# Token attention by pairs of heads: 64-row score tiles, and one maximum and one exponential over two PSUM banks

**Profile.** One profiled execution on the slowest core, in us unless ns is written; L12 is line 12 of the kernel. 1 busy time (PEld: TensorE's weight loads), 2 busy tenths in 40 slices (PEclk: granted clock), 3 DMA queues, 4 the chain that ended last, 5 costly groups with the idle time before them and its releaser, 6 DMA issues.

```text
span 908.2 us, 19345 instructions
## 1 busy us (share of the span) xinstructions
PE 799.7 (88%) x7208; PEld 573.3 (63%) x7208; DVE 663.2 (73%) x2460; ACT 538.1 (59%) x1206; POOL 209.2 (23%) x533
## 2 busy tenths in 40 slices
PE   1589899989999999899699989898899999989986
PEld 1357566666668886566455666666657888756653
DVE  5696969879676767747779588987868676676573
ACT  2387787868633335534668778786873423654464
POOL 6212223222312211102401222213232121110220
PEclk9999999999999999899899999999999999979969
DMA  6000000000000000000000000000000000000000
GB/s 201 3 1 2 1 1 2 1 1 2 1 2 2 2 1 1 1 2 1 4 4 8 1 2 1 2 1 2 1 2 2 2 2 1 1 1 1 1 1 12
DMA packets 3551, 6.41 MB, mean 7 GB/s; under 512 B 2777, under 2 KB 2921, under 8 KB 3201
## 3 DMA queue, kind: packets, MB, share of 16 engines
q1 hardware_dynamic: 2946, 4.67, 1.7%
q0 software_dynamic: 512, 0.53, 0.3%
HBM read 4.59 MB, written 0.52 MB: 6 GB/s over the span
## 4 chain that ended last, share of the span: by engine, by line
PE 57%; DVE 22%; ACT 12%; issue 4%; POOL 2%; DVEq 0%; ACTq 0%; POOLq 0%
PE both L591 6%; DVE nm L1214 5%; PE both L531 4%; ACT pr L951 4%; PE both L566 4%; PE both L785 4%; PE both L816 3%; PE both L540 3%; PE both L615 3%; PE both L524 3%; PE both L580 3%; PE both L681 2%; PE both L695 2%; ACT rT L939 2%; PE both L846 2%
## 5 line engine op out<-in xcount | busy, mean ns | idle before, releaser
L1214 DVE TENSOR_REDUCE nm<-both 128x2 f32<-128x512 f32 x256 | 168.0, 681 | 22.9 <-PE both L566 22.2
L951 ACT ACTIVATE pr<-both 128x512 f32<-128x512 f32 x256 | 142.5, 610 | 10.6 <-PE both L580 9.3
L566 PE MATMUL both<-rT 128*128 128x256 bf16 x512 | 93.7, 279 | 13.6 <-DVE nm L1214 5.7
L580 PE MATMUL both<-rT 128*128 128x256 bf16 x512 | 91.4, 274 | 10.1 <-ACT pr L951 6.6
L1457 POOL TENSOR_SCALAR var<-mv 128x2 f32<-128x2 f32 x104 | 23.0, 221 | 319.5 <-DVE mv L1126 187.2
L1458 POOL TENSOR_TENSOR rstd<-var,minus_half 128x2 f32<-128x2 f32 x120 | 84.7, 707 | 9.4
L531 PE MATMUL both<-resident,hT 128*128 128x64 f32 (+3 forms) x416 | 76.7, 308 | 6.0 <-ACT hT L917 4.8
L531 PEld LDWEIGHTS both<-resident,hT 128*128 128x128 f32 x416 | 62.8, 204 | 18.4 <-ACT hT L917 7.3
L917 ACT COPY hT<-both 64x256 f32<-64x256 f32 x120 | 44.0, 372 | 48.6 <-PE both L524 47.7
L566 PEld LDWEIGHTS both<-rT 128*128 128x128 bf16 x512 | 41.9, 100 | 47.1 <-DVE nm L1214 20.0
L939 ACT COPY rT<-both 64x1024 bf16<-64x1024 bf16 x64 | 64.3, 1005 | 10.1 <-PE both L540 8.9
(11 more groups left out here) (243 smaller groups left out, 2066.9 us busy)
## 6 DMA issues: line engine op xcount, KB each, us to landing
resident<-packed SPq DMA_DIRECT2D x1, 2728.0 KB
resident<-packed SPq DMA_DIRECT2D x1, 621.6 KB
pr<-packed SPq DMA_DIRECT2D x1, 512.0 KB
out<-s SPq DMA_DIRECT2D x8, 64.0 KB, 1.7
tokens<-table,ids POOLq DMA_INDIRECT x16
rT<-nmT SPq DMA_DIRECT2D x16, 4.0 KB
rT<-nmT SPq DMA_DIRECT2D x8, 1.0 KB
pr<-packed SPq DMA_DIRECT2D x1, 102.0 KB
```

The costliest lines, as they stand in the source:

```text
L566: last = pe.matmul(by_turns[n % 2][:, t * S:(t + 1) * S], qTa[c][:, n // 2, t * P:(t + 1) * P], kT[c][:, n // 2, n % 2, :], start=True, st ...
L580: last = pe.matmul(by_turns[n % 2][:, t * S:(t + 1) * S], kT[c][:, n // 2, n % 2, t * P:(t + 1) * P], qTb[c][:, n // 2, :], start=True, st ...
L951: eng.activation(pr[c][:, n, :], by_turns[n % 2][:], ACT.Exp, scale=TOK_HD ** -0.5).then_inc(sig["exp"][c], 1)
L1214: dve.tensor_reduce(nm[c][:].rearrange("p (t h) -> p t h", t=TILES)[:, :, n], by_turns[n % 2][:].rearrange("p (t s) -> p t s", t=TILES), X ...
```

**Old kernel.**

| what | before |
|---|---|
| time, median of 3 runs | 910.35 us (909.39 to 911.7) |
| the profiled execution, time | 910.14 us |
| the profiled execution, span | 908.2 us |
| granted TensorE clock, mean | 0.968 of full speed |
| PE (TensorE) busy | 799.7 us, 88% |
| PEld (weight loads) busy | 573.3 us, 63% |
| DVE (VectorE) busy | 663.2 us, 73% |
| ACT (ScalarE) busy | 538.1 us, 59% |
| POOL (GpSimd) busy | 209.2 us, 23% |
| chain that ended last, by engine | PE 57%, DVE 22%, ACT 12%, issue 4%, POOL 2% |
| busy between 100 and 150 us, in the token layers | PE 46.65, PEld 32.85, DVE 41.20, ACT 40.52, POOL 12.42 us |
| busy between 250 and 300 us, in the causal attention | PE 47.79, PEld 38.45, DVE 33.60, ACT 18.19, POOL 9.47 us |

**Reference program.**

```python
h = emb[x] + _POS_ENC[:L][None, :, :]          # (8, 256, 64)
for l in range(4):
    q = jnp.einsum('bsd,hdk->bhsk', h, wq[l])  # 8 heads of 8
    k = jnp.einsum('bsd,hdk->bhsk', h, wk[l])
    v = jnp.einsum('bsd,hdk->bhsk', h, wv[l])
    scores = jnp.einsum('bhsk,bhtk->bhst', q, k) * scale
    w = jax.nn.softmax(scores, axis=-1)
    att = jnp.einsum('bhst,bhtk->bhsk', w, v)
    att = att.transpose(0, 2, 1, 3).reshape(B, L, D_MODEL)
    att = att @ wo[l] + bo[l]
    h = _layernorm(h + att, gamma[l], beta[l])
    ffn = jax.nn.relu(h @ w1[l] + b1[l]) @ w2[l] + b2[l]
    h = _layernorm(h + ffn, gamma[l], beta[l])
```

**Change tried.**

- `kT` holds the keys of a pair once, on 128 partitions, with no zeros; its memset and one of two copies go.
- A score matmul contracts over the 64 rows of its head, at row position 0 or 64; the two heads of a pair go to the two banks, and one signal is given for the pair.
- One maximum and one exponential cover both banks of a pair, 128x1024, in place of two of 128x512.
- The values of all 8 heads are issued in one turn, after the last exponential.
- The tables of turns are written anew, with fewer turns where there are fewer steps.

```diff
--- before.py
+++ after.py
@@ -177,7 +177,7 @@
     [("hb", TOK_LAYERS), ("ss", 2 * TILES), ("wide", GATE_BANKS + EXPERTS)],
     [("part1", 2 * TILES * TOK_LAYERS), ("parts", 1), ("gated", GATE_BANKS)],
     [("clear_a", 3), ("clear_b", CLEAR_B), ("clear_c", 1), ("silu", SILU_ROUNDS)],
-    [("clear_k", 1), ("hc", 3 * TILES)],
+    [("hc", 3 * TILES)],
     [("ob", 2 * TILES), ("t2", SILU_ROUNDS + EXPERTS)],
     [("v8", TOK_LAYERS + 1), ("logits", 2)],
     [("k_turned", TOK_LAYERS + 1), ("gT", 3)],
@@ -187,8 +187,8 @@
     [("q_turned", 2 * TOK_LAYERS + 2), ("moe", 2)],
     [("att", TOK_LAYERS + 1), ("stream", 2)],
 ]
-OWN = {"dve": 125, "exp": 42, "hT": 21, "kT": 13, "k_parts": 10, "max": 42, "mv": 26, "oT": 11, "o_turned": 7,
-       "pool": 21, "proj": 9, "qkv": 5, "rstd": 15, "scores": 84, "turned": 22, "values": 12, "stored": 16}
+OWN = {"dve": 125, "exp": 26, "hT": 21, "kT": 9, "k_parts": 10, "max": 26, "mv": 26, "oT": 11, "o_turned": 7,
+       "pool": 21, "proj": 9, "qkv": 5, "rstd": 15, "scores": 52, "turned": 22, "values": 12, "stored": 16}
 FIRST, HOLDER, EACH = {}, {}, dict(OWN)
 for group in SHARED:
     at = 0
@@ -232,62 +232,56 @@
 TURNS = {
     "PE": (
...
     "ACT": (
...
     "DVE": (
...
     "POOL": (
...
     "SP": (
...
@@ -386,7 +380,7 @@
         rT = per("rT", [P, ATT_HEADS, S])
         half_rT = [t[:].rearrange("p n s -> p (n s)").bitcast(BF16) for t in rT]
         n_kT, n_qT = PAIRS * 2 * S, PAIRS * S
-        kT = [t[:, 0:n_kT].rearrange("p (q a s) -> p q a s", q=PAIRS, a=2) for t in half_rT]
+        kT = [t[:, 0:n_qT].rearrange("p (q s) -> p q s", q=PAIRS) for t in half_rT]
         pair_rT, xT = [t[:, 0:ATT_PAIRS, :] for t in rT], [t[:, X_SLOT, :] for t in rT]
         qTa, qTb = ([t[:, a:a + n_qT].rearrange("p (q s) -> p q s", q=PAIRS) for t in half_rT]
                     for a in (n_kT, n_kT + n_qT))
@@ -514,6 +508,7 @@
             cnt = Counts(g)
             bs, bt = bank[c]
             by_turns = (bt, bs)
+            halves = [(dst, slice(D * a, D * a + D)) for a, dst in enumerate(by_turns)]
 
             def wait(name, k=1):
                 pe.wait_ge(sig[name][c], cnt(name, k))
@@ -557,42 +552,39 @@
                 turn_pairs(qn[c], bt, "q_turned")
                 yield
                 wait("qTa")
-                for n in range(TOK_HEADS):
-                    if n < 2:
-                        wait("kT")
-                    else:
-                        pe.wait_ge(sig["max"][c], cnt.now("max") + n - 1)
+                wait("kT")
+                for q in range(PAIRS):
+                    if q:
+                        wait("max")
                     for t in range(TILES):
-                        last = pe.matmul(by_turns[n % 2][:, t * S:(t + 1) * S], qTa[c][:, n // 2, t * P:(t + 1) * P],
-                                         kT[c][:, n // 2, n % 2, :], start=True, stop=True)
+                        for dst, r in halves:
+                            last = pe.matmul(dst[:, t * S:(t + 1) * S], qTa[c][r, q, t * P:(t + 1) * P], kT[c][r, q, :],
+                                             start=True, stop=True, tile_position=(r.start, 0))
                     last.then_inc(sig["scores"][c], 1)
                     yield
-                cnt("max", TOK_HEADS)
+                wait("max")
                 wait("max_split")
                 turn_pairs(qn[c], bs, "q_turned")
                 yield
-                for n in range(TOK_HEADS):
-                    if n < 2:
-                        wait("qTb")
-                    else:
-                        pe.wait_ge(sig["exp"][c], cnt.now("exp") + n - 1)
+                wait("qTb", 2)
+                for q in range(PAIRS):
+                    if q:
+                        wait("exp")
                     for t in range(TILES):
-                        last = pe.matmul(by_turns[n % 2][:, t * S:(t + 1) * S], kT[c][:, n // 2, n % 2, t * P:(t + 1) * P],
-                                         qTb[c][:, n // 2, :], start=True, stop=True)
+                        for dst, r in halves:
+                            last = pe.matmul(dst[:, t * S:(t + 1) * S], kT[c][r, q, t * P:(t + 1) * P], qTb[c][r, q, :],
+                                             start=True, stop=True, tile_position=(r.start, 0))
                     last.then_inc(sig["scores"][c], 1)
                     yield
                 wait("v8")
+                wait("exp")
                 for half in range(2):
-
-                    yield
-                    pe.wait_ge(sig["exp"][c], cnt.now("exp") + TOK_HEADS - 1 + half)
                     for t in range(TILES):
                         for j in range(4):
                             last = pe.matmul(by_turns[half][32 * j:32 * j + 32, 0:S], v8[c][:, t, 4 * half + j, :],
                                              pr[c][:, 4 * half + j, t * S:(t + 1) * S], start=(t == 0), stop=(t == 1),
                                              tile_position=(0, 32 * j), skip_group_check=True)
                     last.then_inc(sig["values"][c], 1)
-                cnt("exp", TOK_HEADS)
                 yield
                 wait("oT", 2)
                 for half in range(2):
@@ -630,7 +622,6 @@
             yield
             wait("hT", 2)
             feats = (hT[c][0:D], xT[c][D:P])
-            halves = [(dst, slice(D * a, D * a + D)) for a, dst in enumerate(by_turns)]
 
 
             for k in range(2):
@@ -932,23 +923,18 @@
                 eng.copy(v8[c][:, :, :, 0:TOK_HD], y[:, :, 2 * D:3 * D].rearrange("p t (h k) -> p t h k", k=TOK_HD)
                          ).then_inc(sig["v8"][c], 1)
                 yield
-                if l == 0:
-                    wait("clear_k")
                 wait("k_turned")
-                for a in range(2):
-                    eng.copy(kT[c][SLOT * a:SLOT * (a + 1), :, a, :],
-                             bs.bitcast(BF16)[SLOT * a:SLOT * (a + 1), :].rearrange("p (q s) -> p q s", q=PAIRS)
-                             ).then_inc(sig["kT"][c], 1)
+                eng.copy(kT[c][:].rearrange("p q s -> p (q s)"), bs.bitcast(BF16)).then_inc(sig["kT"][c], 1)
                 yield
                 wait("q_turned", 2)
                 for half in range(2):
                     eng.copy(qTb[c][:, 2 * half:2 * half + 2, :].rearrange("p q s -> p (q s)"),
                              bs.bitcast(BF16)[:, half * 2 * S:(half + 1) * 2 * S]).then_inc(sig["qTb"][c], 1)
                 yield
-                cnt("scores", TOK_HEADS)
-                for n in range(TOK_HEADS):
+                cnt("scores", PAIRS)
+                for q in range(PAIRS):
                     wait("scores")
-                    eng.activation(pr[c][:, n, :], by_turns[n % 2][:], ACT.Exp, scale=TOK_HD ** -0.5).then_inc(sig["exp"][c], 1)
+                    eng.activation(pr[c][:, 2 * q:2 * q + 2, :], both[c][:], ACT.Exp, scale=TOK_HD ** -0.5).then_inc(sig["exp"][c], 1)
                     yield
                 for half in range(2):
                     yield
@@ -1183,7 +1169,6 @@
                                   w("enc", t * D, (t + 1) * D).rearrange("p (t d) -> p t d", t=1), ALU.add
                                   ).then_inc(sig["h"][c], 1)
 
-            dve.memset(kT[c], 0.0).then_inc(sig["clear_k"][c], 1)
             yield
             wait("h", TILES)
 
@@ -1209,20 +1194,20 @@
                 wait("q_turned")
                 dve.tensor_copy(qTa[c][:].rearrange("p q s -> p (q s)"), bt.bitcast(BF16)).then_inc(sig["qTa"][c], 1)
                 yield
-                for n in range(TOK_HEADS):
+                for q in range(PAIRS):
                     wait("scores")
-                    dve.tensor_reduce(nm[c][:].rearrange("p (t h) -> p t h", t=TILES)[:, :, n],
-                                      by_turns[n % 2][:].rearrange("p (t s) -> p t s", t=TILES), X_AXIS, ALU.max, negate=True
+                    dve.tensor_reduce(nm[c][:].rearrange("p (t q a) -> p a t q", t=TILES, a=2)[:, :, :, q],
+                                      both[c][:].rearrange("p a (t s) -> p a t s", t=TILES), X_AXIS, ALU.max, negate=True
                                       ).then_inc(sig["max"][c], 1)
                     yield
 
-                wait("max", TOK_HEADS)
+                wait("max", PAIRS)
                 yield from step(dve.tensor_copy(qn[c][:, :, SPLIT_ROWS], nm[c][:]))
                 yield from step(dve.tensor_tensor(nr[c][:], nm[c][:], qn[c][:, :, SPLIT_ROWS], ALU.subtract))
                 yield from step(dve.tensor_copy(qn[c][:, :, SPLIT_ROWS + 1], nr[c][:]))
                 yield from step(dve.tensor_tensor(qn[c][:, :, SPLIT_ROWS + 2], nr[c][:], qn[c][:, :, SPLIT_ROWS + 1], ALU.subtract), "max_split")
                 cnt("q_turned")
-                cnt("scores", TOK_HEADS)
+                cnt("scores", PAIRS)
                 wait("o_turned")
                 o = bt[:].rearrange("p (n k) -> p n k", k=32)
```

(51 more changed lines are left out.)

**Outcome.** Change in run time: +0.4%.

The changed kernel takes 914.46 us (median of 6 runs, 913.8 to 916.72) beside 910.49 us for the kernel before (6 runs): a ratio of 1.004, 95% interval 1.0023 to 1.0056. It is slower by 0.4%, about 4 us, while every engine works less.

A forecast was written before the change was run, and what follows sets the result against it. It took TensorE, VectorE and ScalarE as all loaded, the last-ending chain mostly over TensorE. Savings of 32, 6, 9 and about 6 us made 53; with 13 taken off for lost overlap, it expected 870 us, range 846 to 893.

The forecast's parts named there:

- the sum: Token layers: score matmuls 32 us, exponentials 6, key copies 9 and maxima about 6 save 53 us; 13 taken off.
- The 13: Token layers: us taken off the saving because both banks are filled, then both read, 256 times, and values wait.
- The other three chains cover most of that: Token layers: other chains' work was to hide most of the lost fill-and-read overlap, leaving 13 us.
- The 53 us: Token layers: total forecast saving on the chain from score matmuls, exponentials, key copies and maxima.
- the way to the other side: Token layers: turns fail to cover lost overlap, 0.25 us in 256 rounds, 64 us back, near 921 us; slower 0.07.
- TensorE's half price: Score matmuls: paired 64-row tiles take half as much each as 128-row matmuls, 0.11 us each.
- 32 and 9: Chain savings in us: 32 from the two score matmul lines, 9 from making two key copies one.
- 56 us of array time: TensorE: array time saved by making all 1024 score matmuls paired 64-row tiles, from 113 us.
- the 0.21 counted on: ScalarE: us saved per merge, a double exponential taking about 1.01 us in place of 1.22.
- The 27 us: ScalarE: time saved over 128 double exponentials, of which 6 us were counted on the chain.
- 12 us for the readers: Chain saving from merged readers: 6 us for exponentials on ScalarE, about 6 for maxima on VectorE.
- The shares of the chain: Last-ending chain: score lines about 7% (64 us, half saved), exponentials 4% and key copies 2%, counted as 6 and 9 us.

**Why the prediction was wrong.**

The forecast was 870 us, faster with a chance of 0.88; measured were 914.46 us against 910.49, slower by 0.4%. The main cause: a pair of heads now fills both of a chain's PSUM banks before either is read, and both are read before either is filled again, so that a chain loses the overlap of filling and reading, and this costs about what all the rest of the change saves. Put alone into the kernel before, the lost overlap cost 18 us when both kernels had their tables of turns (the fixed order in which each engine serves the four chains) from one search (897.66 us against 879.6), and the rest of the change then gave back 16.5 (881.13). In the tables as they were it came with 34 us (946.5 in the doubled tables of the changed kernel, against 912.05), and the rest gave back 32 (946.5 to 914.46). In both settings the token layers became 30 us longer on the path of a chain by the lost overlap alone; in the tables as they were, most of that stands in steps which the edit leaves alone, so part of the 34 us may be the tables'. It was tried with matmuls over 128 rows, which fill both banks in 0.44 us, where the paired tiles of the changed kernel take 0.23.

**The step that failed** was the sum, 53 us saved less 13 for the lost overlap, and both terms failed. The 13 stood on the sentence "The other three chains cover most of that". They cover less: measured alone, the lost overlap cost the kernel 18 to 34 us. In each layer a chain has 6 gaps between pairs (3 at the maxima, 3 at the exponentials). In the trace of the changed kernel none is shorter than 0.49 us and the mean is 1.02, where before the records could overlap by 0.16 and the mean was 0.49: 25.6 us more on every chain over its 8 layers. The four chains do not take turns at paying it. Their work fills the engine meanwhile, but the chain that waits still waits. The 53 us, in turn, were 16.5 to 32 when measured as all that the rest of the change gives back. So with tables from one search the savings were the larger miss, by some 36 us against 5. That fits the traces: inside a pair the changed kernel is faster (1.13 us from the first reader's start to the last one's end, in place of 1.56), but the longer gaps use this up, and the score stages of a chain (in each layer the time from the first reader of the scores to the last) took 121.0 us in all where they had taken 123.3.

The prediction did name the mechanism, as the way to the other side, at 0.25 us in each of 256 rounds and with a small chance (0.07 for slower). Its 921 us lie near the 914.46 by some luck: 64 us lost and 53 saved, where 34 and 32, or 18 and 16.5, were measured.

**TensorE's half price was right in kind.** Four matmuls on 64 rows in pairs took 0.23 us, start to next start, where four on 128 rows took 0.44, and the two score lines fell from 185.1 to 103.5 us of busy time. With the tiles and the single key copy taken out again, and the rest of the change left in, the kernel took 944.63 us, so the two are worth 30 us there; the prediction had counted 32 and 9. It had no term for the change of tiling: each goes with about 0.09 us of TensorE, and there are 491 of them in place of 252, some 21 us as an estimate from these numbers. Of the 56 us of array time that it forecast, TensorE's busy time shows 31.4 where the clock was alike (795.9 to 764.5 us, both kernels with tables from one search). With 64-row tiles head by head, overlap and tables as before, the kernel took 932.39 us against 912.05, although ScalarE had 32 us less to copy. In its trace TensorE has more changes of tiling (590) and ran 85 us at the half clock in place of 58; what share of the 20 us each has was not measured.

**The wide readers were priced by the wrong number.** 610 ns for an exponential of 512 elements is the length of its record, but records of neighbours overlap: four in a row took 2.17 us, 0.54 each, and back to back they start 0.49 us apart (25th percentile of the starts). One of 1024 elements has a record of 1.02 us and starts 0.92 us before its successor by the same measure, so where readers run back to back a merge saves some 0.06 us and not the 0.21 counted on. The 27 us that the prediction saw on ScalarE were 11.8 in busy time (142.5 to 130.7), and with the wide readers and the values in one turn added to the lost overlap the kernel went from 946.5 to 944.63 us, which these runs cannot tell from nothing; the prediction had counted 12 us for the readers. The Trainium skill has a sentence that fits, page "TensorEngine Tiling (Array Packing)", section "PSUM Bottleneck": "Tiling speeds up TensorE but not PSUM evacuation". The traces agree: with 64-row tiles head by head a maximum took 685 ns and an exponential 610, where they had taken 681 and 610.

**The shares of the chain were read as money.** A line with 4% of the chain that ended last gives back its share only while nothing stands in its place. Here waits took the place: between 100 and 150 us TensorE's 46.65 busy us became 41.28 at no gain in pace.

**The order of turns is not the reason.** With tables from one search the kernel before took 879.6 us and the changed kernel 881.13; in the token layers of a chain, the only part that the change touches, the changed kernel was 13.2 us longer (the other blocks came out shorter by about as much, and why is open). Nor is the granted clock what keeps the change from paying: with those tables it stood at 0.967 and 0.969 of full speed. In the first pair it did fall, from 0.968 to 0.946 (the half level, 1.2 GHz, in 99 us of the span in place of 58). What that cost was not measured, so the 4 us there may be the clock's in part.

**Left open.** The steps of a token layer outside the score stages took a chain longer with the change (245.6 to 254.8 us; with tables from one search 215.0 to 240.1), although a key copy fell away in each layer. The values, which now wait for the last exponential, are a small part (from the last exponential's end to the last value matmul's, 16.6 to 20.4 us on a chain); the changes of tiling and the order may be others, and none was tried alone. Left open is also why the first pass of token layers became 5.7 us shorter and the second 6.4 us longer (first score matmul to last value matmul, 213.3 to 207.6 us and 219.5 to 225.9); the tables of the two passes differ, and refitted tables moved such stretches by more than that.

**What to carry to other kernels.**

Before merging two instructions that alternate between two buffers, ask what the alternation hides: one instruction over both turns fill and read into a series, and each chain that does it then waits, once for each round, at least for the fill and the signals (0.49 us here). Price a merged instruction by the distance between starts of the old ones when they run back to back, not by the length of their records. Where engines have idle time and the work is a few serial chains, freed engine time is worth only what it shortens on a chain; moving one wait in the old kernel, with no work saved, shows what that wait costs; where orders are fixed, fit both kernels' orders by the same search first.

**What the runs showed that was not expected.**

A change between matmuls over 128 rows and over 64 rows costs TensorE about 0.09 us: the start of a matmul over 128 rows came 200 ns after the last score matmul of 64 rows, and 109 ns after one of 128 rows (medians, traces of after and before). So row tiles in short stretches lose part of their gain: the two heads of a pair take 0.23 us, and 0.31 when work over 128 rows follows, where full rows take 0.44.

The order of turns alone was worth 33 us: with nothing but other strings of turns the kernel before went from 912.46 to 879.6 us, eight times what the change moved, and to the other side.
